# Making and storing the experts' transposed rows one stage earlier

**Profile.** One profiled execution on the slowest core, in us unless ns is written; L12 is line 12 of the kernel. 1 busy time (PEld: TensorE's weight loads), 2 busy tenths in 40 slices (PEclk: granted clock), 3 DMA queues, 4 the chain that ended last, 5 costly groups with the idle time before them and its releaser, 6 DMA issues. The chain is left out here.

```text
span 707.2 us, 20142 instructions
## 1 busy us (share of the span) xinstructions
PE 656.9 (93%) x5305; PEld 614.7 (87%) x5306; DVE 568.2 (80%) x2312; ACT 451.0 (64%) x1288; POOL 360.5 (51%) x664
## 2 busy tenths in 40 slices
PE   5799999999999789999999995899999999999990
PEld 3589989999999778899998983899999999999990
DVE  6969998877888689998888685247888877888887
ACT  1477888878878649887877860555555555555540
POOL 2557777677755554654434101245556556556550
PEclk9899999999999999999999996799999999999995
DMA  8753462121000024222212120323444444444432
GB/s 217 213 145 113 126 197 86 58 69 46 24 9 2 1 77 124 93 90 82 75 67 89 67 76 0 107 94 120 145 139 133 144 138 133 144 138 133 143 95 76
DMA packets 92660, 71.21 MB, mean 101 GB/s; under 512 B 6572, under 2 KB 84150, under 8 KB 92598
## 3 DMA queue, kind: packets, MB, share of 16 engines
q1 hardware_dynamic: 91440, 69.96, 31.9%
q10 hardware_dynamic: 1158, 0.53, 0.3%
HBM read 28.98 MB, written 8.45 MB: 53 GB/s over the span
## 5 line engine op out<-in xcount | busy, mean ns | idle before, releaser
L328 POOL TENSOR_SCALAR sb_z<-sb_X,sb_rstd_both,sb_shift_both 128x128 f32<-128x128 f32 x256 | 119.5, 482 | 112.5 <-DVE sb_shift_both L147 36.1
L1381 PE MATMUL banks<-sb_zT,sb_MASK 128*128 128x128 f32 x1024 | 137.0, 277 | 1.2 <-ACT sb_zT L1432 1.2
L1394 PE MATMUL banks<-sb_w2x,sb_uT 128*128 x1024 | 136.2, 276 | 0.2 <-DVE sb_MASK L1506 0.2
L1442 ACT ACTIVATE sb_uT<-banks 128x512 f32<-128x512 f32 x128 | 76.4, 597 | 85.2 <-PE banks L1381 85.2
L1381 PEld LDWEIGHTS banks<-sb_zT,sb_MASK 128*128 128x128 f32 x1024 | 126.3, 194 | 1.6 <-ACT sb_zT L1432 1.6
L1394 PEld LDWEIGHTS banks<-sb_w2x,sb_uT 128*128 128x128 f32 x1024 | 125.5, 193 | 0.4 <-issue 0.4
L336 ACT ACTIVATE sb_p_s<-sb_l_s,sb_nmax 128x128 f32<-128x128 f32 x256 | 100.3, 408 | 4.6 <-DVE sb_l_s L731 2.7
L1354 POOL TENSOR_TENSOR sb_xv<-sb_z,sb_e_s 128x512 f32<-128x512 f32 x32 | 40.6, 1269 | 121.6 <-issue 93.0
L483 POOL TENSOR_SCALAR sb_h_s<-sb_p_s,sb_rden,sb_nought 128x128 f32<-128x128 f32 x128 | 68.7, 550 | 62.2 <-DVE sb_rden L753 62.1
L1515 DVE SCALAR_TENSOR_TENSOR sb_t_s<-banks,sb_weight,sb_xv 128x128 f32<-128x128 f32 x128 | 44.2, 346 | 55.2 <-PE banks L1394 51.5
L328 POOL TENSOR_SCALAR sb_z<-sb_X,sb_run_rstd,sb_run_shift 128x128 f32<-128x128 f32 x128 | 57.1, 458 | 15.5 <-DVE sb_run_shift L147 15.1
(11 more groups left out here) (213 smaller groups left out, 1556.5 us busy)
## 6 DMA issues: line engine op xcount, KB each, us to landing
sb_MASK<-sb_w1x SPq DMA_DIRECT2D x124, 128.0 KB, 2.0
sb_X<-in_x SPq DMA_DIRECT2D x32, 256.0 KB, 3.6
sb_adj_in<-in_adj SPq DMA_DIRECT2D x32, 256.0 KB, 3.3
sb_x_copy<-sb_X SPq DMA_DIRECT2D x32, 256.0 KB, 2.3
sb_e_s<-d_b SPq DMA_DIRECT2D x32, 256.0 KB, 3.5
out_x<-sb_adj_in SPq DMA_DIRECT2D x32, 256.0 KB, 2.8
sb_MASK<-sb_mask SPq DMA_DIRECT2D x32, 128.0 KB, 3.1
sb_mask<-sb_MASK SPq DMA_DIRECT2D x32, 128.0 KB, 2.0
```

Of the source, the lines that this page charges most:

```text
L328: i = pool.tensor_scalar(z[:, j * D:(j + 1) * D], m.X[:, bass.ds(s * W + j * D, D)], rstd[:, j:j + 1], shift[:, j:j + 1], ALU.mult, ALU.add)
L1381: i = pe.matmul(bk[:, H_B + j % 2, n * P:(n + 1) * P], m.w1_top[:, q, TOPK * j + n // CH, (n % CH) * P:(n % CH + 1) * P], m.zT[:, q, j * D ...
L1394: i = pe.matmul(bk[:, Y_B + j, n * D:(n + 1) * D], m.g_s[:, j % 2, (n * CH + c) * P:(n * CH + c + 1) * P], w2[:, bass.ds(e[n] + c * D, D)] ...
L1442: act.activation(m.g_s[:, j % 2, :], bk[:, H_B + j % 2, :], ACT.Gelu).then_inc(g_ready, 1)
```

**Timings so far.**

- median of 3 runs (lowest, highest): 708.35 us (707.75, 709.36)
- profiled execution: own time, span: 709.12 us, 707.2 us
- busy: PE, PEld, DVE, ACT, POOL: 656.9, 614.7, 568.2, 451.0, 360.5 us
- mean granted TensorE clock: 0.966
- L328 POOL `z<-X,rstd_both,shift_both`, one of 256: 482 ns
- L1381 and L1394 PE, products of the experts, 1024 records each: 137.0, 136.2 us

**Task.**

```python
x = x + _L0_gnn_ref(_layernorm(x), adj, ...)
x = x + _L0_ffn_ref(_layernorm(x), ...)
x = x + _L1_gnn_ref(_layernorm(x), adj, W, a)      # second attention
x = x + _L1_ffn_ref(_layernorm(x), Wr, br, W1, b1, W2, b2, gamma, beta)

# _L1_gnn_ref
Wh = h @ W
e = leaky_relu((Wh @ a[:D])[:, :, None] + (Wh @ a[D:])[:, None, :], 0.2)
attention = softmax(where(adj > 0, e, NEG_BIG))
return relu(attention @ Wh)

# _L1_ffn_ref: 8 experts, the best 2 of each graph
logits = mean(x, axis=1) @ Wr + br                 # mean over the nodes of a graph
routing_weights = softmax(scaled(softmax(logits)))
top_w, top_i = top_k(routing_weights, 2); top_w = softmax(top_w)
h = gelu(xf @ W1[e] + b1[e])                       # 128 -> 256
y = h @ W2[e] + b2[e]                              # 256 -> 128
out = sum over the two experts of top_w * y
return layer_norm(out + x, gamma, beta)
```

**Patch.** For the first 28 groups (`KEPT`) of the second attention, the mean products are replaced: GpSimd makes the experts' normalised rows nine frames behind, TensorE transposes them, ScalarE copies them out of PSUM, VectorE sums them over the nodes, and a DMA stores them to DRAM. The last four groups keep the mean products. In the experts the transposed rows of the 28 groups come by DMA; GpSimd still makes the untransposed ones, which the sum with b2 reads. The first group's W1 columns are copied, and a Gelu is evaluated once, inside `route`. On VectorE the last frames and the last pair of groups are reordered: scalings and additions of earlier groups come before the last group's products are read, and the last pair multiplies by gamma within its chain.

```diff
+KEPT = NG - 4
 # layer1, sync
-                if f.live(8):
+                if f.live(15) and f.group_below(15, KEPT):
+                    s, q = f.group(15), f.slot(15, 2)
+                    sp.wait_ge(zT3_copied, s + 1)
+                    hold(sp, m)
+                    sp.dma_start(grp(m.d_zT, s), m.e_s[:, q, :]).then_inc(zT_kept[q], 16)
+                if not f.body and f.live(8) and f.group(8) >= KEPT:
...
                     sp.dma_start(m.x_copy[:, k, :], grp(m.X, s)).then_inc(x_copied[k], 16)
 # layer1, gpsimd
+                if f.live(9) and f.group(9) < KEPT:
...
+                    pool.wait_ge(rstd_done, (p + BEHIND) * Rstd.STEPS)
+                    if s >= 2:
+                        pool.wait_ge(t3_done, s - 1)
+                    make_z(pool, m, s, m.uT[:, q, :], rstd, shift, z3_ready)
 # layer1, tensor (after the products with pT)
+                if f.body or f.live(10) and f.it * UN + f.k < NG + 4:
+                    rows_again(f.group(10), f.slot(10, 2), f.past(10, 1))
...
-                if f.live(8):
+                if not f.body and f.live(8) and f.group(8) >= KEPT:
+            def rows_again(s, q, past):
+                pe.wait_ge(z3_ready, s + 1)
+                if past:
+                    pe.wait_ge(zT3_copied, s)
+                transpose_graphs(pe, bk[:, ZT3_B, :], m.uT[:, q, :], m.ident, t3_done)
 # layer1, scalar (last in the step)
+                if f.live(10) and f.group_below(10, KEPT):
+                    s, q = f.group(10), f.slot(10, 2)
+                    act.wait_ge(t3_done, s + 1)
+                    if f.past(10, 2):
+                        act.wait_ge(zT_kept[q], 16 * (2 * f.it - 5 + f.k // 2))
+                        act.wait_ge(summed, s - 1)
+                    act.copy(m.e_s[:, q, :], bk[:, ZT3_B, :]).then_inc(zT3_copied, 1)
 # layer1, vector (last in the step, SUMS = 15 frames behind)
+            def sum_nodes(s, q):
+                v.wait_ge(zT3_copied, s + 1)
+                v.tensor_reduce(m.node_sums[:, bass.ds(s * GRP, GRP)], by_graph(m.e_s[:, q, :]), AX.X, ALU.add)\
+                 .then_inc(summed, 1)
 # route, scalar (vector copies the other columns in the same way)
+            act.activation(gelu_of_max, nmax, ACT.Gelu).then_inc(s_act, 1)
+            act.wait_ge(s_v, 31)
...
+                act.copy(m.w1_top[:, 0, n, :], m.w1x[:, :, :].rearrange("p e f -> p (e f)")[:, bass.ds(e[n], FF)])\
+                   .then_inc(m.e_w1_copied, 1)
 # route, sync
+            for q in range(2):
+                sp.dma_start(m.zT[:, q, :], grp(m.d_zT, q)).then_inc(m.e_zT_in[q], 16)
 # experts, sync
                         sp.wait_ge(h_done, GRP * (s - 1))
+                        if f.group_below(0, KEPT):
+                            sp.dma_start(m.zT[:, q, :], grp(m.d_zT, s)).then_inc(zT_in[q], 16)
 # experts, tensor (scalar: the copy to zT likewise)
-                if f.live(0):
+                if f.live(0) and not f.group_below(0, KEPT):
...
                     transpose_graphs(pe, bk[:, T_B, :], m.z[:, q, :], m.ident, t_done)
 # experts, vector, frame of the last group (scale: L1481; add_x: L1531)
+                if last == 1:
+                    add_x(NG - 5, f.slot(4, 4), f.it - 1)
+                    v.wait_ge(rstd_done, (NG // 2 - 1) * STEPS)
+                    for s in (NG - 4, NG - 3):
+                        scale(s, s % 4, ((NG // 2 - 2) % 2), s % 2)
+                    add_x(NG - 4, (NG - 4) % 4, (NG - 4) // 4)
 # experts, vector, after the frames
+            def last_pair():
...
+                    statistics(v, m.stats, m.o_s[:, slots[u], :], 0, u, stats_done)
...
+                for n in range(STEPS):
+                    rstd.step(n, p, m.rstd[:, r, :], None)
+                    if n in (2, 5):
+                        k = slots[n // 3]
+                        v.tensor_tensor(by_graph(m.f_s[:, k, :]), by_graph(m.o_s[:, k, :]),
+                                        m.gamma[:, :].unsqueeze(1).to_broadcast([P, GRP, D]), ALU.mult)\
+                            .then_inc(with_gamma, 1)
+                    if n == 8:
+                        add_x(NG - 3, (NG - 3) % 4, (NG - 3) // 4)
...
+                        i = v.scalar_tensor_tensor(m.out_s[:, k, c], m.f_s[:, k, c],
+                                                   m.rstd[:, r, GRP * u + j:GRP * u + j + 1], m.xb_s[:, k, c],
+                                                   ALU.mult, ALU.add)
+                    i.then_inc(out_ready, 1)
```

More of the change, by code:

```diff
@@ L52, in group, with group_below @@
         return self.it * UN + (self.k - lag)
+    def group_below(self, lag, n):
+        return self.body or self.it * UN + self.k - lag < n
     def pair(self, lag=0):
@@ L873, in layer1 @@
         rstd = Rstd(nc, both, rstd_done)
+        z3_ready, t3_done, zT3_copied, summed = sem("z3_ready"), sem("t3_done"), sem("zT3_copied"), sem("summed")
+        zT_kept = [sem(f"zT_kept{i}") for i in range(2)]
         CHAINS, CENTRE_W2 = NG // 2 + BEHIND - 2, 10
@@ L876, in layer1 @@
         bk = m.banks
-        T_B, PT_B, WH_B, S_B, MEAN_B, O_B = 0, 1, 2, 3, 5, 6
+        T_B, PT_B, WH_B, S_B, MEAN_B, ZT3_B, O_B = 0, 1, 2, 3, 4, 5, 6
         block = ctx.enter_context(nc.Block())
@@ L894, in step @@
                                      .partition_broadcast(P)).then_inc(b1_in, 16)
-                if f.live(8):
+                if f.live(15) and f.group_below(15, KEPT):
[4 more added lines that the diff above has]
+                if not f.body and f.live(8) and f.group(8) >= KEPT:
                     s, k = f.group(8), f.slot(8, 4)
                     sp.wait_ge(x_done, s + 1)
-                    hold(sp, m)
-                    if f.past(8, 4):
-                        sp.wait_ge(mean_done, s - 3)
                     sp.dma_start(m.x_copy[:, k, :], grp(m.X, s)).then_inc(x_copied[k], 16)
-            run_frames(sp, step, 8, 4)
+            run_frames(sp, step, 15, 4)
+            for q in range(2):
+                sp.wait_ge(zT_kept[q], 16 * KEPT // 2)
         @block.gpsimd
@@ L907, in step @@
             def step(f):
-                if f.past(0, 2):
+                if f.live(0) and f.past(0, 2):
                     s, q = f.group(), f.slot(0, 2)
@@ L913, in step @@
                     first_z(pool, m, s, q, p)
+                if f.live(9) and f.group(9) < KEPT:
+                    s, q = f.group(9), f.slot(9, 2)
+                    p = s // 2
+                    rstd, shift = (before_and_after(t, p, 1, GRP * q, GRP) for t in (both.rstd, both.shift))
+                    pool.wait_ge(rstd_done, (p + BEHIND) * Rstd.STEPS)
+                    if s >= 2:
+                        pool.wait_ge(t3_done, s - 1)
+                    make_z(pool, m, s, m.uT[:, q, :], rstd, shift, z3_ready)
                 t = f.it * UN + f.k - CENTRE_W2
@@ L928, in centre_w2 @@
                         .then_inc(m.w2_made, 1)
-            run_straight(step, 0)
+            run_straight(step, 8)
         @block.tensor
@@ L972, in step @@
                     i.then_inc(o_done, 1)
+                if f.body or f.live(10) and f.it * UN + f.k < NG + 4:
+                    rows_again(f.group(10), f.slot(10, 2), f.past(10, 1))
                 if not f.body and f.it * UN + f.k == NG + 4:
+                    rows_again(KEPT - 2, 0, True)
+                    rows_again(KEPT - 1, 1, True)
                     centre_experts()
-                if f.live(8):
+                    pe.wait_ge(s_read, GRP * NG)
+                if not f.body and f.live(8) and f.group(8) >= KEPT:
                     s, k = f.group(8), f.slot(8, 4)
-                    pe.wait_ge(x_copied[k], 16 * (f.it - 1))
+                    pe.wait_ge(x_copied[k], 16)
                     p = f.pair(8 + f.k % 2)
-                    pe.wait_ge(rstd_done, (p + BEHIND if f.body else min(p + BEHIND, CHAINS)) * Rstd.STEPS)
+                    pe.wait_ge(rstd_done, CHAINS * Rstd.STEPS)
                     for j in range(GRP):
-                        i = pe.matmul(bk[:, MEAN_B, bass.ds(s * GRP + j, 1)], m.x_copy[:, k, j * D:(j + 1) * D],
+                        i = pe.matmul(bk[:, MEAN_B, (s - KEPT) * GRP + j:(s - KEPT) * GRP + j + 1], m.x_copy[:, k, j * D:(j + 1) * D],
                                       before_and_after(both.rstd, p, 1, GRP * (f.k % 2) + j, 1), start=True, stop=True)
                     i.then_inc(mean_done, 1)
+            def rows_again(s, q, past):
[3 more added lines that the diff above has]
+                transpose_graphs(pe, bk[:, ZT3_B, :], m.uT[:, q, :], m.ident, t3_done)
             def centre_experts():
@@ L995, in centre_experts @@
                 i.then_inc(w1_done, 1)
-            run_frames(pe, step, 8, 1)
+            run_frames(pe, step, 8, 4)
         @block.scalar
@@ L1038, in step @@
                     act.copy(m.xv[:, k, :, D:2 * D], by_graph(bk[:, WH_B, :])).then_inc(wh_copied, 1)
-            run_frames(act, step, 4, 4)
+                if f.live(10) and f.group_below(10, KEPT):
```

(141 more changed lines are left out.)

**Outcome.** New time over old: 1.019, so slower.

The changed kernel takes 721.47 us, median of 4 runs (720.21 to 723.91), against 708.05 us for the kernel before in the same comparison: ratio 1.019, interval 1.0166 to 1.0214. It is 13.4 us slower where 17 us less were forecast.

The account below looks back on a forecast made before the run. TensorE was taken to bound the second attention and the experts. Experts 12.5, attention 0, start 2 and end 4 summed to 18.5 us less, taken as 17 for lost overlap: 691 us, range 685 to 700.

Parts of the forecast that it names:

- The attention, put at 0: Second attention: TensorE's savings lost to added VectorE, ScalarE and GpSimd work; 0, between 3 us less and 8 us more.
- VectorE becomes the bound at about 5.1 us: Second attention: VectorE, 4.45 us a group, gains a 0.67 us sum and sets the period, with TensorE at about 4.8.
- The experts, put at 12.5 us less: Experts: 28 of 32 groups lose four TensorE transposes, 0.45 us each group, 12.5 us less on the path.
- The start, put at 2 us less: Start of the experts: table load (1.28 us), first copies and first transposes leave the path, about 2 us less.
- The end, put at 4 us less: After the last product: VectorE's scalings and additions of finished groups move ahead, the last ones merge; about 4 us less.
- The rival that was named: Attention: nearly full VectorE, ScalarE, GpSimd wait for one another; period grows 0.8 us, 22 us over 28 groups; slower 0.04.

**Why the prediction was wrong.**

**The main cause is a two-slot buffer that comes back late.** ScalarE copies a group's transposed rows into one of two slots only when the store of the group two before has landed. The changed kernel issues that store 15 frames behind, in the queue after the mask load of the same step, and that load waits until VectorE has read the scores that TensorE makes in the very frame in which ScalarE wants the slot. Scores, mask load, store, 2.1 us to landing, copy, and then ScalarE's other copies that TensorE needs for the next scores thus form a ring, and wherever the copy waited, the ring's length set the pace, not any engine's work. Before, TensorE began a group's scores every 5.26 us; between 290 and 420 us of the changed kernel the steps were 4.9 to 11.0 us, and 11 copies waited 27.3 us there for their store. With the store issued 14 frames behind, and nothing else altered, the wait fell to 0.4 us and the kernel took 707.49 us in place of 721.47: the whole loss of 13.4 us is gone. A part of that is TensorE's clock: between 300 and 400 us the mean granted was 0.93 with the stalls and 1.00 without them.

**The attention, put at 0 (between 3 us less and 8 more), cost 25.4 us.** The step that failed is the period taken as the busiest engine's work ("VectorE becomes the bound at about 5.1 us"). That holds only if no buffer's round trip is longer, and the trips were not followed. Of the 25.4 us, 19.8 lie between the first and the last scores and 5.6 in the drain after them. Of the 19.8, the store's wait made 14.6; the other 5.2 stay with the wait gone and vanish when VectorE's 28 sums over the nodes are left out as well (156.6 us, as before). So VectorE was named rightly as the engine that binds once the wait is gone, and these 5.2 us lie inside the range given (3 less to 8 more); only their middle, 0, was too low. With the store issued earlier VectorE is 95% busy between 300 and 400 us, and its small steps of 128x16 had become longer, 278 ns for the seed of 1/std against 185 before, while GpSimd's busy time in the attention rose from 66.3 us to 118.7. That GpSimd's work made them longer is likely, but no run tried it.

**The drain, from the last scores to the routing, was put at nothing without a reason, and lost 5.6 us.** Timelines of the kernel before (L1101 is the last addition to x, L993 the centring of the experts' weights) and of the kernel after (the same are L1139 and L1024; L1005 are the last mean products, L906 the last stores):

```profile
419.71 0.69 DVE L1101 TENSOR_TENSOR sb_X<-sb_X,sb_h_s 128x512 f32<-128x512 f32 x1 [1.20 <-ACT sb_h_s L1016]
420.12 5.30 PE L993 MATMUL banks<-sb_w1x,sb_consts 128*128 128x256 f32 x16
```

```profile
440.73 3.91 POOL L332 TENSOR_SCALAR sb_uT<-sb_X,sb_rstd_both,sb_shift_both 128x128 f32<-128x128 f32 x8 [1.95 <-PE banks L325]
...
442.25 0.76 DVE L1139 TENSOR_TENSOR sb_X<-sb_X,sb_h_s 128x512 f32<-128x512 f32 x1 [0.93 <-ACT sb_h_s L1047]
...
443.62 9.89 SPq L906 DMA_DIRECT2D d_zT<-sb_e_s  x3
...
445.61 4.87 PE L1024 MATMUL banks<-sb_w1x,sb_consts 128*128 128x256 f32 x16
...
450.31 3.63 PE L1005 MATMUL banks<-sb_rstd_both,sb_x_copy 128*128 128x1 f32 x32
...
452.51 0.59 ACT L1076 COPY sb_e_s<-banks 128x512 f32<-128x512 f32 x1 [7.92 <-DVE sb_node_sums L1167]
```

Before, TensorE began to centre the weights 0.4 us after the start of that addition. Now the rows of the last two kept groups, which GpSimd makes until 444.64, stand ahead in TensorE's order, and the centring begins 3.4 us after it: 3.0 of the 5.6 us. Another 2.2 lie ahead of the addition, which starts 12.9 us after the last scores and not 10.7, and 0.4 behind the centring's start, where the last copy waits 7.92 us for a sum on VectorE and its store ends the stage; the routing begins at 455.7. This reading rests on the trace; no kernel with another order was tried. The drain also moves with TensorE's clock: with the earlier store and without the sums it took 27.7 us, and the centring in it 6.03 us at a granted clock of 0.58, most of the time at the lower level.

**The experts, put at 12.5 us less for the four transposes that 28 groups lose, gave 9.6; with the attention's store issued a frame earlier, 10.9.** The mechanism was right: between 520 and 690 us TensorE stays busy 169.4 of 170 us, and the loads of rows are not waited for. Of the 2.9 us that are missing, 0.45 were counted twice: the first group's transposes ran at 443.10 us, ahead of the first product, and so belong to the start. Another 0.9 us are TensorE's waits for VectorE, now 88% busy (three, the longest 0.48 us, in one of the last frames). Where the rest went is not shown.

**The start, put at 2 us less for a table load, copies and transposes moved off the path, gave 1.3. The end, put at 4 us less for work of finished groups moved ahead on VectorE, gave 0.3.** The step that failed at the end: the work moved ahead was taken to cost nothing there, as if VectorE were idle. It was behind. In the kernel after, its timeline beside GpSimd's:

```profile
695.69 1.05 DVE L134 TENSOR_SCALAR sb_var<-sb_stats 128x8 f32<-128x8 f32 x1
...
696.92 1.05 DVE L136 TENSOR_SCALAR sb_nhv<-sb_stats 128x8 f32<-128x8 f32 x1
...
698.01 1.19 DVE L138 TENSOR_SCALAR sb_seed<-sb_var 128x8 int32<-128x8 int32 x1
...
705.67 3.19 DVE L1534 SCALAR_TENSOR_TENSOR sb_xv<-sb_MASK,sb_rstd,sb_gamma 128x128 f32<-128x128 f32 x8
708.77 0.68 DVE L1544 TENSOR_TENSOR sb_adj_in<-sb_xv,sb_x_copy 128x512 f32<-128x512 f32 x1
709.38 0.60 DVE L1599 SCALAR_TENSOR_TENSOR sb_t_s<-banks,sb_weight,sb_xv 128x128 f32<-128x128 f32 x2
```

```profile
695.45 1.27 POOL L1423 TENSOR_TENSOR sb_xv<-sb_z,sb_e_s 128x512 f32<-128x512 f32 x1 [2.71 <-issue]
696.67 2.50 POOL L1429 TENSOR_TENSOR sb_x_copy<-sb_X,sb_beta 128x512 f32<-128x512 f32 x2
```

TensorE's last product ended at 706.0, but VectorE first finished the moved scalings and additions and turned to the last group at 709.38. From its last read it then needs 7.5 us (711.53 to 719.03) where it needed 12.3 before (692.09 to 704.38): 4.8 us won behind the read, 4.4 lost ahead of it, since that read ended 5.5 us after TensorE and not 1.1.

**The rival that was named (engines waiting for one another, 713 us) had the right place and direction, but the slower side got only 4%, and its mechanism was another: engines close to full.** None was full, so it is luck that its 22 us come close to the 25.4. The busy engines in the profile before said nothing of the ring, because the store did not exist there; it could be read from the diff: slots, the queue's order, and the wait of the load ahead of the store.

**What to carry to other kernels.**

When a stage gets a new transfer out of a buffer, write down for one slot the ring from "filled" to "free again": what the queue has ahead of the transfer, what that waits for, and in which frame the slot is wanted; a sum of busy times per engine is a lower bound of the period only. If the busiest engines' shares fall in a stage that got more work, and no other engine fills up, look for such a ring before anything else; here moving the issue by one frame won back 14.0 us. Work moved ahead of a last read is free only if the engine is idle there.

**What the runs showed of the hardware.**

Three steps of VectorE on 128x8 elements, 0.17 us each a little later (712.96 to 713.54), took 1.05, 1.05 and 1.19 us, and each ended within 0.1 us of the end of one of GpSimd's 128x512 additions (696.72, 697.95 and 699.17). The Trainium skill, page "SBUF — State Buffer", section "Who interferes with whom", says that the two engines share a port pair, that `tensor_scalar` can take it, and that the engine that comes second blocks fully until the first is done; this trace agrees, with 1.05 us for a step of 0.17. At the end of this kernel it took about 2.8 us (1.05 + 1.05 + 1.19 less 3 x 0.17) of VectorE's time where VectorE was behind; whether the kernel ended later by as much is not shown.

A store of 256 KB from SBUF to DRAM took 2.0 us from issue to landing (median of 28), with the late issue and with the earlier one alike; only the issue was moved, and the wait for it fell from 27.3 to 0.4 us.
